# A place for each of the 16 tiles in the gathering stage of a mixture-of-experts layer

## What was changed

The stage's Python loops are written out over all 16 tiles, and every tile has its own place in `x_sb`, `e_sb[0]`, `e_sb[1]` and the small statistics tiles. `shared_sum` is loaded by 8 DMAs of two tiles each, all issued at the start. The gathers read `place` directly. The root (`pow`, with -0.5) is taken for two tiles at once, and comes on GpSimd three pairs behind the gathers. VectorE forms `shift = -mean * rstd` for each pair; the last scaling, `rstd * x + shift`, moves to ScalarE and writes over `e_sb[0]`, from where the tile is stored. VectorE's steps of neighbouring tiles are interleaved. On the diff's right side `c.half` is a 128x2 tile that holds -0.5.

```diff
@@ -1890,117 +1890,99 @@
     with ExitStack() as ctx:
         room = Room(nc, ctx, tag + "g")
         sb, sem = room.sb, room.sem
-        R = 4
-        x_sb = sb("x_sb", [P, R, D], F32)
-        e_sb = [sb(f"e{a}_sb", [P, R, D], F32) for a in range(2)]
-        place_now = [sb(f"place_now{a}", [P, R], I32) for a in range(2)]
-        y_sb = sb("y_sb", [P, R, D], F32)
-        stats = sb("stats", [P, 6], F32)
-        mv = sb("mv", [P, R, 2], F32)
-        veps = sb("veps", [P, R, 1], F32)
-        rstd = sb("rstd", [P, R, 1], F32)
-        x_loaded = [sem(f"x_loaded{u}") for u in range(R)]
-        gathered = [sem(f"gathered{u}") for u in range(R)]
-        y_stored = [sem(f"y_stored{u}") for u in range(R)]
-        y_ready = sem("y_ready")
-        picked, var_ready, rstd_ready, own, apart = (sem("picked"), sem("var_ready"), sem("rstd_ready"), sem("own"),
-                                                     sem("apart"))
+
+        N = TILES
+        x_sb = sb("x_sb", [P, N, D], F32)
+        e_sb = [sb(f"e{a}_sb", [P, N, D], F32) for a in range(2)]
+        stats = sb("stats", [P, N, 6], F32)
+        mv = sb("mv", [P, N, 2], F32)
+        veps = sb("veps", [P, N], F32)
+        rstd = sb("rstd", [P, N], F32)
+        shift = sb("shift", [P, N], F32)
+        x_loaded = [sem(f"x_loaded{n}") for n in range(N // 2)]
+        gathered = [sem(f"gathered{n}") for n in range(N)]
+        first, second, stat, mean_ready = sem("first"), sem("second"), sem("stat"), sem("mean_ready")
+        var_ready, rstd_ready, shift_ready = sem("var_ready"), sem("rstd_ready"), sem("shift_ready")
+        y_ready, y_stored = sem("y_ready"), sem("y_stored")
         block = ctx.enter_context(nc.Block())
         y_rows = x_out.rearrange("(n p) d -> n p d", p=P)
-        s_rows = shared_sum.rearrange("(n p) d -> n p d", p=P)
-        N = TILES
+        s_rows = shared_sum.rearrange("(m n p) d -> m p n d", n=2, p=P)
 
         @block.sync
         def _(sp):
-            def load(i, u):
-                n = i * R + u
+            for m in range(N // 2):
+                sp.dma_start(x_sb[:, 2 * m:2 * m + 2, :], s_rows[m]).then_inc(x_loaded[m], 16)
+            for n in range(N):
                 sp.wait_ge(y_ready, n + 1)
-                sp.dma_start(x_sb[:, u, :], s_rows[bass.ds(n, 1)].rearrange("o p d -> (o p) d")).then_inc(x_loaded[u], 16)
-
-            def store(i, u):
-                n = i * R + u
-                sp.wait_ge(y_ready, n + R + 1)
-                sp.dma_start(y_rows[bass.ds(n, 1)].rearrange("o p d -> (o p) d"), y_sb[:, u, :]).then_inc(y_stored[u], 16)
-
-            for u in range(R):
-                sp.sem_inc(y_stored[u], 16)
-                load(0, u)
-            with sp.Fori(0, N // R - 1) as i:
-                for u in range(R):
-                    load(i + 1, u)
-                    store(i, u)
-            for u in range(R):
-                store(N // R - 1, u)
-            for u in range(R):
-                sp.wait_ge(y_stored[u], N // R * 16 + 16)
+                sp.dma_start(y_rows[n], e_sb[0][:, n, :]).then_inc(y_stored, 16)
+            sp.wait_ge(y_stored, 16 * N)
 
         @block.gpsimd
         def _(pool):
-            def gather(i, u):
-                n = i * R + u
-                pool.wait_ge(y_ready, n + 1)
-                pool.sem_inc(picked, 1)
-                for a in range(2):
-                    nc.gpsimd.tensor_copy(place_now[a][:, u:u + 1], place[a][:, bass.ds(n, 1)]).then_inc(picked, 1)
-                pool.wait_ge(picked, n * 3 + 3)
-                pool.sem_inc(apart, 1)
+            def gather(n):
                 for a in range(2):
                     nc.gpsimd.indirect_dma_start(
-                        out=e_sb[a][:, u, :], out_offset=None, in_=sorted_y[0:UNITS * ROWS, :],
-                        in_offset=bass.IndirectOffsetOnAxis(ap=place_now[a][:, u:u + 1], axis=0)).then_inc(gathered[u], 16)
-
-            def root(n, u):
-                pool.wait_ge(var_ready, n + 1)
-                nc.gpsimd.tensor_tensor(rstd[:, u, :], veps[:, u, :], c.half[:, 0:1], ALU.pow).then_inc(rstd_ready, 1)
-
-            for u in range(R):
-                gather(0, u)
-            with pool.Fori(0, N // R - 1) as i:
-                for u in range(R):
-                    root(i * R + u, u)
-                    gather(i + 1, u)
-            for u in range(R):
-                root(N - R + u, u)
+                        out=e_sb[a][:, n, :], out_offset=None, in_=sorted_y[0:UNITS * ROWS, :],
+                        in_offset=bass.IndirectOffsetOnAxis(ap=place[a][:, n:n + 1], axis=0)).then_inc(gathered[n], 16)
+
+            def root(m):
+                pool.wait_ge(var_ready, m + 1)
+                two = slice(2 * m, 2 * m + 2)
+                nc.gpsimd.tensor_tensor(rstd[:, two], veps[:, two], c.half[:, 0:2], ALU.pow).then_inc(rstd_ready, 1)
+
+            LAG = 3
+            for m in range(N // 2 + LAG):
+                if m < N // 2:
+                    gather(2 * m)
+                    gather(2 * m + 1)
+                if m >= LAG:
+                    root(m - LAG)
+
+        @block.scalar
+        def _(act):
+            for n in range(N):
+                act.wait_ge(shift_ready, n // 2 + 1)
+                nc.scalar.activation(e_sb[0][:, n, :], x_sb[:, n, :], ACT.Identity, bias=shift[:, n:n + 1],
+                                     scale=rstd[:, n:n + 1]).then_inc(y_ready, 1)
 
         @block.vector
         def _(dve):
-            STEPS = 4
-
-            def add(i, u):
-
-                n = i * R + u
-
-                def step(k, ins):
-                    ins.then_inc(own, 1)
-                    dve.wait_ge(own, n * STEPS + k)
-
-                dve.wait_ge(x_loaded[u], i * 16 + 16)
-                dve.wait_ge(gathered[u], i * 32 + 32)
-                for a in range(2):
-                    wt = weight[a][:, bass.ds(n, 1)]
-                    step(1 + a, nc.vector.scalar_tensor_tensor(x_sb[:, u, :], e_sb[a][:, u, :], wt, x_sb[:, u, :],
-                                                               ALU.mult, ALU.add))
-                step(3, nc.vector.bn_stats(stats[:, :], x_sb[:, u, :]))
-                dve.sem_inc(apart, 1)
-                step(4, nc.vector.bn_aggr(mv[:, u, :], stats[:, :]))
-                nc.vector.tensor_scalar(veps[:, u, :], mv[:, u, 1:2], LN_EPS, None, ALU.add).then_inc(var_ready, 1)
-
-            def normalise(i, u):
-                dve.wait_ge(rstd_ready, i * R + u + 1)
-                dve.wait_ge(y_stored[u], i * 16 + 16)
-                nc.vector.tensor_scalar(y_sb[:, u, :], x_sb[:, u, :], mv[:, u, 0:1], rstd[:, u, :],
-                                        ALU.subtract, ALU.mult).then_inc(y_ready, 1)
-
-            dve.sem_inc(y_ready, R)
-            add(0, 0)
-            with dve.Fori(0, N // R - 1) as i:
-                for u in range(R):
-                    add(i + (u + 1) // R, (u + 1) % R)
-                    normalise(i, u)
-            for u in range(R):
-                if u + 1 < R:
-                    add(N // R - 1, u + 1)
-                normalise(N // R - 1, u)
+            def add(a, n, src, ready):
+                nc.vector.scalar_tensor_tensor(x_sb[:, n, :], e_sb[a][:, n, :], weight[a][:, n:n + 1], src,
+                                               ALU.mult, ALU.add).then_inc(ready, 1)
+
+            def mean(n):
+                dve.wait_ge(stat, n + 1)
+                nc.vector.bn_aggr(mv[:, n, :], stats[:, n, :]).then_inc(mean_ready, 1)
+
+            def variance(m):
+                two = slice(2 * m, 2 * m + 2)
+                dve.wait_ge(mean_ready, 2 * m + 2)
+                nc.vector.tensor_scalar(veps[:, two], mv[:, two, 1], LN_EPS, None, ALU.add).then_inc(var_ready, 1)
+
+            def shifts(m):
+                two = slice(2 * m, 2 * m + 2)
+                dve.wait_ge(rstd_ready, m + 1)
+                nc.vector.scalar_tensor_tensor(shift[:, two], mv[:, two, 0], -1.0, rstd[:, two],
+                                               ALU.mult, ALU.mult).then_inc(shift_ready, 1)
+
+            for n in range(N + 8):
+                if n < N:
+                    dve.wait_ge(x_loaded[n // 2], 16)
+                    dve.wait_ge(gathered[n], 32)
+                    add(0, n, x_sb[:, n, :], first)
+                if 1 <= n <= N:
+                    mean(n - 1)
+                if n < N:
+                    dve.wait_ge(first, n + 1)
+                    add(1, n, x_sb[:, n, :], second)
+                if 2 <= n <= N and n % 2 == 0:
+                    variance(n // 2 - 1)
+                if n >= 9 and n % 2:
+                    shifts((n - 9) // 2)
+                if n < N:
+                    dve.wait_ge(second, n + 1)
+                    nc.vector.bn_stats(stats[:, n, :], x_sb[:, n, :]).then_inc(stat, 1)
 
 
 def moe_layout(a):
```

## The computation

```python
top_v, top_i = jax.lax.top_k(probs, 2)                 # 2 of 8 experts for each row
top_v = top_v / top_v.sum(axis=-1, keepdims=True)
...
out = out + cur * combine[:, e:e + 1]                  # the two experts' outputs, weighted
out = out + jax.nn.sigmoid(x @ shared_gate_w.T) * shared
...
x = _layernorm(x + ffn(x), axis=-1)                    # (x - mean) / sqrt(var + 1e-5)
```

## Baseline

| | |
|---|---|
| median of 3 runs | 2666.41 us (2663.12 to 2669.14) |
| the profiled execution's own time | 2663.2 us |
| its span in the profile | 2661.5 us |
| PE busy | 2141.1 us, 80% of the span |
| DVE busy | 1737.9 us, 65% |
| POOL busy | 1199.1 us, 45% |
| ACT busy | 694.5 us, 26% |
| DMA, whole span | 89 GB/s |
| first and last DMA issue of the stage's own loads | 1452.3 and 1524.1 us |
| first load of the next sublayer | 1539.45 us |

### One profiled run, no edit

How to read it: one execution, slowest core, us unless ns; L and a number is a source line. 1 busy time by engine, 2 the same in 40 slices (tenths; PEclk the granted TensorE clock), 3 DMA queues, 4 the chain that set the end, 5 groups by cost and what they waited for, 6 DMA issues and landing times. The chain is left out here.

```text
span 2661.5 us, 45753 instructions
## 1 busy us (share of the span) xinstructions
PE 2141.1 (80%) x14866; PEld 1715.8 (64%) x14867; DVE 1737.9 (65%) x3652; ACT 694.5 (26%) x2151; POOL 1199.1 (45%) x1596
## 2 busy tenths in 40 slices
PE   7999986777699999699987058887588998957776
PEld 6777755777688998688986036665377777633332
DVE  4666665997777667444343557878456666638987
ACT  3333331220311111121211023333233333323332
POOL 2434345996355555434241625555234344413333
PEclk9999987996899999899998568888699999889998
DMA  4213125652634333434322721010211110031111
GB/s 143 72 64 112 69 111 143 131 128 76 209 103 123 102 101 122 139 123 130 119 99 91 203 96 33 32 39 32 95 59 46 32 49 31 25 131 36 47 47 40
DMA packets 117086, 238.37 MB, mean 90 GB/s; under 512 B 12704, under 2 KB 33824, under 8 KB 114944
## 3 DMA queue, kind: packets, MB, share of 16 engines
q1 hardware_dynamic: 97920, 180.56, 20.6%
q0 software_dynamic: 9856, 39.85, 4.7%
q10 hardware_dynamic: 9216, 16.78, 3.1%
HBM read 160.97 MB, written 76.19 MB: 89 GB/s over the span
## 5 line engine op out<-in xcount | busy, mean ns | idle before, releaser
L92 PE MATMUL moes_gu_ps<-moes_xT_hi,moes_wu_hi 128*128 128x256 f32 x704 | 202.3, 287 | 7.8 <-DVE moes_wd_lo L1691 7.8
L412 POOL TENSOR_SCALAR mha_p_sb<-mha_p_sb,mha_rsum 128x128 f32<-128x128 f32 (+1 forms) x256 | 104.0, 425 | 220.9 <-DVE mha_rsum L774 220.8
L93 PE MATMUL moes_gu_ps<-moes_xT_lo,moes_wu_hi 128*128 128x256 f32 x704 | 202.0, 287 | 0.0
L94 PE MATMUL moes_gu_ps<-moes_xT_hi,moes_wu_lo 128*128 128x256 f32 x704 | 201.8, 287 | 0.0
L412 POOL TENSOR_SCALAR cross_p_sb<-cross_p_sb,cross_rsum 128x256 f32<-128x256 f32 x256 | 117.7, 478 | 177.6 <-DVE cross_rsum L774 177.6
L412 POOL TENSOR_SCALAR gqa_p_sb<-gqa_p_sb,gqa_rsum 128x128 f32<-128x128 f32 (+1 forms) x256 | 112.3, 439 | 141.1 <-DVE gqa_rsum L774 126.0
L668 ACT ACTIVATE cross_p_sb<-cross_s_ps,cross_nmax 128x256 f32<-128x256 f32 x256 | 117.8, 472 | 218.6 <-DVE cross_nmax L768 218.5
L92 PE MATMUL moee_gu_ps<-moee_xT_hi,moee_w_hi 128*128 128x256 f32 x504 | 147.8, 293 | 27.7 <-issue 27.7
L668 ACT ACTIVATE mha_p_sb<-mha_s_ps,mha_nmax 128x128 f32<-128x128 f32 (+1 forms) x256 | 104.2, 419 | 205.3 <-DVE mha_nmax L765 205.3
L668 ACT ACTIVATE gqa_p_sb<-gqa_s_ps,gqa_nmax 128x128 f32<-128x128 f32 (+1 forms) x256 | 104.1, 419 | 181.3 <-DVE gqa_nmax L765 181.3
L93 PE MATMUL moee_gu_ps<-moee_xT_lo,moee_w_hi 128*128 128x256 f32 x504 | 146.9, 292 | 0.0
(11 more groups left out here) (471 smaller groups left out, 7083.1 us busy)
## 6 DMA issues: line engine op xcount, KB each, us to landing
moee_wraw<-in_moe_experts POOLq DMA_DIRECT2D x24, 768.0 KB, 5.2
sorted_x<-mha_zeros SPq DMA_DIRECT2D x16, 1024.0 KB, 7.9
moes_mx_w<-in_mx_weights SPq DMA_DIRECT2D x48, 256.0 KB, 2.7
moee_x_sb<-sorted_x SPq DMA_DIRECT2D x22, 512.0 KB, 3.9
sorted_y<-moee_o_sb SPq DMA_DIRECT2D x21, 512.0 KB, 3.0
moes_stage<-in_moe_shared SPq DMA_DIRECT2D x11, 768.0 KB, 4.2
convb_strip_hi<-strips ACTq DMA_DIRECT2D x32, 256.0 KB, 3.7
convb_strip_lo<-strips ACTq DMA_DIRECT2D x32, 256.0 KB, 4.2
```

The source lines that it names most:

```text
L92: nc.tensor.matmul(out, lhs[0], rhs[0], start=first, stop=False)
L93: nc.tensor.matmul(out, lhs[0], rhs[1], start=False, stop=False)
L94: return nc.tensor.matmul(out, lhs[1], rhs[0], start=False, stop=last)
L412: last = nc.gpsimd.tensor_scalar(p, p, rsum[:, u % 2, a, tt:tt + 1], out_scale, ALU.mult, ALU.mult)
```

## Forecast, written ahead of the run

Bounded before by a ring through GpSimd and VectorE, afterwards by GpSimd's chain or transfers at nearly equal ends, the stage would end near 1512 to 1514 instead of 1539.5: 26 us off, giving 2640.5 us, 8 times in 10 between 2633 and 2650.

## On the chip

Change in run time: -0.99%.

The changed kernel took 2640.12 us (median of 4 runs, 2638.02 to 2646.37) where the kernel before took 2667.77 us beside it: a ratio of 0.9901, 95% interval 0.9878 to 0.9925. The profiled execution took 2639.2 us, its span is 2637.6 us.

What follows compares the result with a forecast made beforehand.

Steps and rivals of the forecast that it cites:

- a ring: Stage before the change: copies, two gathers, root, VectorE's normalising and 0.82 us idle make one turn of 5.10 us, setting the pace.
- GpSimd's new chain: GpSimd in the changed stage: 32 gathers take 42 us, five pairs' roots 4.5 us; last gather issued near 1499.5.
- The floor of the transfers: Changed stage: 57 us of DMA time (0.65 x 88), counted from 1453, keep the stage from ending before 1510.
- The tail: Behind the last gather: landing, two adds, statistics, root, shift, two scalings and last store take some 13 us, giving 1512.
- VectorE's relief: In the stage, VectorE loses 16 x 0.55 us of normalising to ScalarE and keeps about 40 us, which stays hidden.
- The matrix engine's clock: Before the next stage, the matrix engine's clock is low with or without the change; no size given.
- The strongest way to the other side: Load and store contention stretches gathers; a tile exceeds 5.1 us, stage keeps 87 us, kernel takes 2671 us; slower given 0.01.

## Looking back

### Why the prediction was right, and where it was not

The forecast was 2640.5 us, 8 times in 10 between 2633 and 2650, with 26 us off the stage; measured were 2640.12 us and 25.7 us. That the totals agree to 0.4 us is partly luck, as executions of the changed kernel lie up to 8 us apart. In the stage two errors partly cancelled: the last gather ended 1.1 us earlier than said, and what follows it took 2.6 us longer.

The main cause of the measured outcome: the stage went at the pace of GpSimd's instruction chain, and the change shortened that chain, from the first gather to the last, from 74.3 to 45.1 us for the 16 tiles. Two of its parts do nearly all of it. Reading the place column directly shortened the stage from 87.2 to 71.4 us; a place in SBUF for every tile, to 73.8 us; the two together, to 62.6 us, where the whole change reached 61.5. In all three the loops were written out as well, for which the rows allow about 4 us where copies are left and 0.4 us where they are not.

- **What bounded the stage.** I took it for a ring: place copies, two gathers, a root, VectorE's normalising, and 0.82 us of idle before the copies for the tile four further on, 5.10 us in all. Right. Each of its two removable parts paid by itself, 15.8 and 13.4 us, and together 24.6 us. That is less than their sum, 29.2. Most of the difference is counted twice: 0.29 of the 1.11 us that a turn lost with 16 places came from shorter copies, which reading directly takes away whole, about 3.5 us over 12 tiles. With both parts GpSimd's rows show no wait for VectorE, whose turn of 3.16 us is level with GpSimd's 3.17.
- **GpSimd's new chain.** I put the last gather's end at 1499.5: 32 gathers at 1.28 to 1.33 us, 42 us, and 4.5 us for five roots of pairs. It came at 1498.4. Only four roots stood between the gathers, for 4.0 us with their gaps, and the gathers took 41.1. This term carried the forecast. With copies of the place column put back, the chain grew by 6.7 us and the stage by 6.5: what is put on this chain shows in full.
- **The floor of the transfers.** I multiplied the DMA share by the window, 0.65 x 88, and called the 57 us a floor that ends at 1510, level with the chain. This step failed. The busy share of a stage that is half idle was no measure of its work: before, a share of 1 stood for 294 GB/s (191 / 0.65), in the changed stage for 343 (264 / 0.77), and in its densest 10 us for 376 (387 / 1.03). At the 387 GB/s that the engines reach when they are full, the stage's 16.8 MB (four times 2,048 rows of 2 KB) are about 43 us, 18 us below the stage. And with the shared sums loaded a second time, 4.2 MB more, the stage grew by only 2.0 us. The wrong floor did no harm because the other bound, the chain, gave the same end; that was luck.
- **The tail.** I gave 13 us from the last gather to the end, with two scalings in it; it took 15.6. In the changed order VectorE makes a pair's shift nine tiles after the pair's first tile, so six tiles were scaled before the last gather landed and ten behind it, one after another for 7.2 us on ScalarE. The last shift was there at 1505.5, 5.2 us before ScalarE was done, where two scalings would have taken 1.6. The other steps came out about 1 us below the 13. This is most of the gain given back: GpSimd's chain became 29.1 us shorter, the stage 25.7 us.
- **VectorE's relief.** I counted the 16 x 0.55 us that leave VectorE as costing no time where they were, hidden behind GpSimd, with about 40 us left on VectorE. Right in the main: it was busy for 36.3 us, and with the scaling back on VectorE the stage grew by 2.2 us, not by 8.8.
- **The matrix engine's clock.** I took the clock behind the stage to be low either way. In the 60.5 us that follow the next sublayer's first load the mean granted clock is 0.70 before and 0.70 after, and within the stage it is 0.50, the lower of the two levels. The shorter pause of PE gave nothing back.
- **The strongest way to the other side** was that crowded transfers stretch a tile to over 5.1 us. The first 20 us were crowded indeed, 387 GB/s in the densest 10, but a gather landed after 4.4 us in the median where it had been 3.6, and as gathers ran several tiles ahead, little of it reached the pace.

What stays open: the medians of the kernel with the two parts alone (2648.8 us) and of the whole change (2640.1) differ by more than their stages do (62.6 and 61.5); their ratios to before, 0.9923 (0.9900 to 0.9947) and 0.9901 (0.9878 to 0.9925), overlap, so no difference between them is shown. What an earlier shift would save at the end of the stage was not tried, and neither were the loops written out alone.

### What to carry to other kernels

When one engine issues gathers, count everything that stands in its turn between two gathers, copies and semaphore steps as well as waits, and take the turn's length from the rows; here the stage followed this sum nearly one for one, 6.5 us for 6.7 with the copies put back. Then look for the next engine whose turn is as long. To bound a stage by its transfers, use the rate seen where the DMA engines are full and the bytes, not the busy share times the length. Where finishing work is delayed by a fixed number of tiles to keep waits short, count how many tiles are left when the last input lands, for that work stands at the end with nothing beside it: ten tiles and 7.2 us here.

### What the runs showed of the hardware

A gather of 128 rows cost GpSimd 0.96 us in the median and mostly a gap of 0.30, and that hardly changed with the load on the transfers: median 0.956 us in the changed kernel and 0.964 with the sums loaded twice (single ones up to 1.41 and 1.48), while landing went from 4.4 to 6.1 us. The Trainium skill, "Perfetto Trace Analysis", section "DMA Instruction — SWDGE (GPSIMD)", says that the profiler ends such an instruction when the last descriptor is written, not when the data has moved; these rows agree. Its section "What 'DMA-bound' means" tells a kernel bound on the DMA engines from one bound on the engine that issues. The changed stage is nearer to the second: 32 gathers with their gaps fill 41 of the 45 us between the first and the last.

The transfers held 387 GB/s between HBM and SBUF for 30 us. The Trainium skill, "DMA: Bandwidth & Descriptors", section "Where 436 GB/s comes from", says that for transfers between HBM and SBUF the HBM side binds, at about 358 GB/s, a figure that it gets by dividing a stack's 716 GB/s between two cores. This program runs on one core, and it was not held to that share.

The wait between the copies of a place column and the gather that reads it was 0.81 us with two bare semaphore increments on GpSimd around the copies, and 0.27 us in a kernel without them. With 16 places and the increments kept it was 0.82. Increments alone were not tried, so that they are the cause is likely, not shown.
